# Thirteen state-space output products half in rounded pieces, and ten tiles of the last attention passes summed by GpSimd

## The chip, the cores and the metric

One Trainium2 chip, one core of it. The kernel is one program, written with explicit engine queues and semaphores: TensorE (PE), VectorE (DVE), ScalarE (ACT), GpSimd (POOL), and SyncE (SP), which issues every DMA. The metric is the device time of one execution in microseconds, the median of several runs.

## What is computed

A two-layer latent model in float32. The state x is 128 tokens of 512 features; a context of 2048 tokens is read twice. Each layer adds three parts to x: cross attention, a sequence mixer, and a feed-forward part. Layer 0: cross attention with 32 heads of 128 and 4 key heads, over 2048 + 128 keys; latent attention; three experts. Layer 1: cross attention with 32 heads and 8 key heads over 2048 keys; a state-space mixer; a feed-forward part with signed weights.

```python

# cross attention (layer 1)
scores = jnp.einsum('blkgd,bmkd->bkglm', q, k) * scale
attn = jax.nn.softmax(scores, axis=-1)
o = jnp.einsum('bkglm,bmkd->blkgd', attn, v).reshape(B, L, NHEAD * HDIM)
return o @ Wo + bo
...

# state-space mixer: 128 heads of 64, one chunk of 128 tokens
hBC = jax.nn.silu(causal_conv4(proj))            # heads, B, C
Y = (Y_diag + Y_off).reshape(b, s, H, P) + hs * D[None, None, :, None]
g = y * jax.nn.silu(gate)
gg = g.reshape(b, s, G, INTER // G)              # 8 groups of 1024
gg = gg * jax.lax.rsqrt(jnp.mean(gg * gg, axis=-1, keepdims=True) + EPS)
out = gg.reshape(b, s, INTER) * norm_w
return jnp.einsum('bsi,oi->bso', out, out_proj_w)
```

The last line is the output product: 8192 inner features into 512.

## The kernel before

**Rounded pieces.** A float32 product can be made plainly or in three passes over rounded pieces (type float32r): an operand a is split into hi = round(a) and lo = a - hi, and hi*hi + hi*lo + lo*hi is accumulated. The helper `three_passes` issues the three. The keys, queries, values of some groups and the gate of the state-space stage are made this way; the output products are plain.

**Cross attention.** `attention_plan` writes out one list of steps, and every engine walks it in order and does its own part. A pass g (of 8) handles four heads: for each key tile of 128 (17 in layer 0, 16 in layer 1) the scores (S, TensorE), their copy to SBUF (KEEP, ScalarE) and running maximum (MAX, VectorE), then, one pass later, the subtraction of the maximum (SUB, VectorE), the exponential (EXP, ScalarE), the sum over tiles (SUM, GpSimd) and the product with the values (PV, TensorE). In the last pass (g = 7) there are no new scores. There GpSimd sums the first `POOL_TILES` = 12 tiles into `total`; VectorE sums the further ones into bank 0 (ACC, the first takes two tiles, issued behind a SUB), adds `total` (TOTAL) and the last tile (ALL), which gives `top`. The copy of the heads out of PSUM is HOLD (ScalarE). SUMT is four transposes of `top` on TensorE, INV a reduction and reciprocal on VectorE. WO j is the output product of head j (TensorE) and XADD j adds it, divided by the sum, to x (VectorE). The results of WO and SUMT in the last pass go to three work banks in turn, each in the order of the plan; a step waits until the bank it gets has been read. GpSimd goes on to the next part's work when its sums are done. The plan ends, for the last pass, with HOLD, ALL, WO 0, SUMT, INV, XADD 0, and then WO j, XADD j for j = 1 to 3. After layer 0 follow the layer norm and the latent attention, whose weights `m_wo` come in eight loads, the later ones issued when TensorE has used an earlier one; after layer 1 the layer norm and the state-space stage.

**State-space stage.** Sixteen blocks of 512 inner features (4 tiles of 128). Each engine has its own order, and in the steady part one iteration i is:

- TensorE (`ssm_pe`): `turn_out(i-1)` four transposes of the gated result, `conv_proj(i+6)`, `mix_heads(i)`, `out_proj(i-1)`, `heads_turned(i+1)`, `gate_proj(i+1)` twelve rounded passes of 512 columns, the last four of them with the pieces `gate_lo`.
- ScalarE (`ssm_act`): `gate_tanh(i)`, `outputs_turned(i-1)` (the transposes to `s_gT`, scaled by `norm_w`), `split_gate(i+1)` (rounds the weights into `gate_hi`, two instructions), `conv_tanh(i+5)`, `conv_first(i+6)`, half of `decays(i+2)`, `hs_copy(i+1)`, `square(i)`, the other half of the decays with one exponential.
- GpSimd (`ssm_pool`): a reciprocal root in every second iteration, `split_gate(i+1)` (four subtractions for `gate_lo`), `skip(i+1)`.
- VectorE (`ssm_dve`): `taps(i+5)` of the convolution (12 instructions), `gate(i)`, `silu(i+5)`, `finish(i)`, `stream(i+1)`, `mix(i+1)`, and in every second iteration `accumulate`, which adds two blocks' output to x.
- SyncE: weights of 1 MB each into a ring of `NSLOT` = 8 slots (`s_w`), in the order conv, output, gate of each iteration, each issued when the item eight places ahead of it has been used (`s_used`).

All output products accumulate in bank 0, two blocks at a time.

## Time and profile before

| | |
|---|---|
| three runs | 1178.1, 1178.96 (median), 1180.19 us |
| profiled execution | 1179.72 us, span 1177.9 us |
| busy in the span | TensorE 1142.3 (97%), VectorE 748.1 (64%), ScalarE 646.8 (55%), GpSimd 551.0 (47%) |
| state-space blocks in steady state | about 977 to 1138 us of the span |
| last pass of attention | layer 0 about 370 to 397, layer 1 about 902 to 928 |

In the rows below, L1720 is line 1720 of the kernel. A row of a timeline begins with its start and its duration in us; x8 is the number of instructions merged in it (a plain float32 product is two, a rounded pass one), and in square brackets stands the idle time of the engine ahead of it and what ended that. TensorE's records overlap, since its ends are modelled, so distances from start to start are read there and not durations. A row of the chain begins with start and share of the chain in us. Lines: L1720 output product, L1685, L1686 and L1690 gate passes, L1710 transposes of the gated result, L1674 those of the heads, L1857 and L1948 the gate's rounding and its subtractions, L1816 the exponential of the decays, L1823 the copy of the heads, L1989 taps, L812 PV, L834 WO, L516 first rounded pass, L1061 TOTAL, L823 SUMT, L1071 the reduction of INV, L1083 XADD, L468 the layer norm's last step, L1251 its transposes in the latent attention.

### The profile page before, as it was taken

How to read it: one execution, taken by the hardware profiler on the slowest of the kernel's cores; microseconds unless marked ns; L12 is line 12 of the kernel's file. 1: busy time of each engine (PE TensorE's matmuls, PEld its weight loads, DVE VectorE, ACT ScalarE, POOL GpSimd, SP SyncE). 2: the span in 40 equal slices, each digit the busy share in tenths (PEclk: the TensorE clock that was granted, in tenths of full speed). 3: DMA queues.
4: the chain of work that ended last, by engine and by line, in shares of the span. 5: the costliest groups of instructions: out<-in, count | busy, mean ns of one | idle time of the engine just before them, and what ended most of it. 6: DMA issues, size and time to landing. Idle time of an engine off the chain costs nothing.

```text
span 1177.9 us, 17410 instructions
## 1 busy us (share of the span) xinstructions
PE 1142.3 (97%) x5975; PEld 859.1 (73%) x5975; DVE 748.1 (64%) x1371; ACT 646.8 (55%) x1305; POOL 551.0 (47%) x453
## 2 busy tenths in 40 slices
PE   8999999999999898999999999999999989999998
PEld 6966768976664466796788689778965587877875
DVE  5376695457677583447645764575466587887784
ACT  5355564545555373236544645455444478887872
POOL 0054765745556200005673757367645445565561
PEclk9999999999999999999999999999999999999999
DMA  8012032022014763201202120212018297888820
GB/s 298 1 37 72 9 99 72 1 72 63 19 36 150 272 229 118 72 10 55 72 10 63 39 79 10 72 30 70 10 36 293 72 326 270 294 315 281 306 90 10
DMA packets 73328, 130.52 MB, mean 111 GB/s; under 512 B 6279, under 2 KB 17034, under 8 KB 72986
## 3 DMA queue, kind: packets, MB, share of 16 engines
q1 hardware_dynamic: 73242, 129.41, 32.7%
q8 instruction: 49, 0.80, 0.3%
q14 instruction: 37, 0.30, 0.1%
HBM read 129.07 MB, written 0.33 MB: 110 GB/s over the span
## 4 chain that ended last, share of the span: by engine, by line
PE 89%; DVE 5%; ACT 3%; issue 2%; DMA 1%; SPq 0%; POOL 0%; POOLq 0%; DVEq 0%; ACTq 0%
PE banks L812 14%; PE banks L516 14%; PE banks L517 14%; PE banks L518 14%; PE banks L1663 5%; PE banks L834 5%; PE banks L727 5%; PE banks L1720 4%; PE banks L1700 2%; PE banks L1685 1%; PE banks L1686 1%; PE banks L1690 1%; PE banks L1460 1%; PE banks L1477 1%; DVE s_conv L1989 1%
## 5 line engine op out<-in xcount | busy, mean ns | idle before, releaser
L1103 POOL TENSOR_TENSOR total<-total,scores 128x512 f32<-128x512 f32 x239 | 311.3, 1303 | 62.7 <-ACT scores L909 47.2
L1028 DVE TENSOR_TENSOR top<-top,banks 128x512 f32<-128x512 f32 x248 | 170.3, 687 | 212.9 <-ACT scores L904 210.2
L904 ACT ACTIVATE scores<-banks 128x512 f32<-128x512 f32 x264 | 157.2, 595 | 223.1 <-PE banks L518 216.2
L812 PE MATMUL banks<-scores,values 128*128 128x512 f32 x398 | 198.8, 593 | 2.5 <-ACT scores L909 2.5
L909 ACT ACTIVATE scores<-scores 128x512 f32<-128x512 f32 x264 | 165.2, 629 | 56.9 <-DVE scores L1044 54.0
L1044 DVE TENSOR_TENSOR scores<-scores,banks 128x512 f32<-128x512 f32 x264 | 176.2, 679 | 1.5 <-PE banks L786 1.5
L516 PE MATMUL banks<-q_hi,k_hi 128*128 128x512 f32 x264 | 156.9, 594 | 1.9 <-DVE q_lo L938 1.2
L1100 POOL COPY total<-scores 128x512 f32<-128x512 f32 x16 | 9.8, 612 | 236.4 <-ACT scores L909 236.4
L1948 POOL TENSOR_TENSOR gate_lo<-s_w,gate_hi 128x512 fp32r<-128x512 f32 x64 | 93.4, 1492 | 51.1 <-ACT gate_hi L1857 51.1
L516 PE MATMUL banks<-wv_hi,ctx_hi 128*128 128x256 f32 x392 | 112.6, 287 | 1.2 <-DVE wv_lo L938 1.2
L518 PE MATMUL banks<-wv_hi,ctx_lo 128*128 128x256 f32 x392 | 110.9, 283 | 0.0
L517 PE MATMUL banks<-wv_lo,ctx_hi 128*128 128x256 f32 x392 | 110.9, 283 | 0.0
L517 PE MATMUL banks<-q_lo,k_hi 128*128 128x512 f32 x264 | 104.1, 394 | 0.0
L812 PEld LDWEIGHTS banks<-scores,values 128*128 128x128 f32 x398 | 74.8, 189 | 39.3 <-issue 14.3
L518 PE MATMUL banks<-q_hi,k_lo 128*128 128x512 f32 x264 | 103.4, 392 | 0.0
L516 PE MATMUL banks<-ctx_hi,wk_hi 128*128 128x512 f32 (+1 forms) x208 | 93.5, 449 | 1.1 <-DVE ctx_lo L559 1.1
L516 PEld LDWEIGHTS banks<-q_hi,k_hi 128*128 128x128 f32 x264 | 49.9, 189 | 46.4 <-issue 30.7
L518 PE MATMUL banks<-ctx_hi,wk_lo 128*128 128x512 f32 (+1 forms) x208 | 79.6, 383 | 0.0
L517 PE MATMUL banks<-ctx_lo,wk_hi 128*128 128x512 f32 (+1 forms) x208 | 79.4, 382 | 0.0
L516 PEld LDWEIGHTS banks<-wv_hi,ctx_hi 128*128 128x128 f32 x392 | 74.9, 191 | 4.3 <-DVE wv_lo L938 1.6
L517 PEld LDWEIGHTS banks<-wv_lo,ctx_hi 128*128 128x128 f32 x392 | 75.0, 191 | 2.7 <-issue 1.0
L1663 PE MATMUL banks<-xlnT,s_w 128*128 128x128 f32 x640 | 75.8, 278 | 0.3 <-ACT xlnT L496 0.3
(302 smaller groups left out, 2185.4 us busy)
## 6 DMA issues: line engine op xcount, KB each, us to landing
s_w<-s_in SPq DMA_DIRECT2D x36, 1024.0 KB, 6.8
ring<-Wq SPq DMA_DIRECT2D x64, 256.0 KB, 4.3
ring<-Wo SPq DMA_DIRECT2D x64, 256.0 KB, 2.8
s_w<-s_out SPq DMA_DIRECT2D x16, 1024.0 KB, 5.7
m_wo<-m_wo SPq DMA_DIRECT2D x8, 1024.0 KB, 7.5
s_acum<-acum_rows SPq DMA_DIRECT2D x16, 512.0 KB, 6.6
e_w<-e_w SPq DMA_DIRECT2D x6, 1024.0 KB, 11.2
ring<-Wk SPq DMA_DIRECT2D x12, 256.0 KB, 3.9
```

What stands on the lines that cost most here:

```text
L516: pe.matmul(dst, w_hi, m_hi, start=start and n == 0, stop=False)
L517: pe.matmul(dst, w_hi, m_lo, start=False, stop=False)
L518: mm = pe.matmul(dst, w_lo, m_hi, start=False, stop=stop and n == len(pairs) - 1)
L727: mm = pe.matmul(dst[:, h * P:(h + 1) * P], w[c][:, h * P:(h + 1) * P], xlnT[:, c, :], start=(c == 0), stop=(c == 3))
L812: pe.matmul(banks[:, OUT_BANKS[g % 2], :], values[:, tile, kv * P:(kv + 1) * P], scores[:, u % SLOTS, :], start=(tile == 0), stop=(tile == ...
L904: nc.scalar.activation(scores[:, u % SLOTS, :], banks[:, u % SCORE_BANKS, :], ACT.Copy).then_inc(self.sem("s_kept"), 1)
L909: nc.scalar.activation(s, s, ACT.Exp).then_inc(self.sem("exps"), 1)
L1028: ins = nc.vector.tensor_tensor(top[:], top[:], s, ALU.max)
L1044: nc.vector.tensor_tensor(s, s, banks[:, MAX_BANK, :], ALU.add).then_inc(self.sem("subs"), 1)
L1103: ins = nc.gpsimd.tensor_tensor(total[:], total[:], s, ALU.add)
L1663: mm = pe.matmul(banks[:, conv_bank(m), t * P:(t + 1) * P], w[:, c, t * P:(t + 1) * P], xlnT[:, c, :], start=(c == 0), stop=(c == 3))
L1948: ins = nc.gpsimd.tensor_tensor(gate_lo[:, c, :], s_w[:, n % NSLOT, c, :], gate_hi[:, c, :].bitcast(F32), ALU.subtract)
```

## The change

Two parts. In the state-space stage the output products of blocks 0 to 12 are made half plainly (feature tiles 0 and 1) and half in rounded pieces (tiles 2 and 3). ScalarE writes tiles 2 and 3 of the scaled transposes rounded, VectorE makes their rests from PSUM (`rests_turned`), ScalarE rounds half of the output weights (`out_hi`, one instruction of 128x1024), and GpSimd subtracts it in place in the ring slot (`out_lo`, two of 128x512). TensorE waits for the two new steps between the plain and the rounded half, and ahead of `turn_out` for the rests of two blocks before. In the last pass of both attentions `POOL_TILES` goes from 12 to 10, and SUMT and INV stand ahead of WO 0. The rest are semaphore bookkeeping (three of the carriers in `STEPS`) and places in SBUF: a few small tensors now share the space of `s_acum`, which the loads into it allow.

```diff
-POOL_TILES = 12
+POOL_TILES = 10
...
-            plan += [("HOLD", g), ("ALL", g), ("WO", g, 0), ("SUMT", g), ("INV", g), ("XADD", g, 0)]
+            plan += [("HOLD", g), ("ALL", g), ("SUMT", g), ("INV", g), ("WO", g, 0), ("XADD", g, 0)]
...
+ROUNDED_OUTPUTS = 13
...
@@ turn_out(b), TensorE @@
                 if b >= 2:
                     pe.wait_ge(*reach("s_gT_ready", b - 1))
+                    pe.wait_ge(*reach("s_gT_rest", min(b - 1, ROUNDED_OUTPUTS)))
...
@@ out_proj(b), TensorE @@
-                for t in range(4):
+                plain = 2 if b < ROUNDED_OUTPUTS else 4
+                for t in range(plain):
                     mm = pe.matmul(banks[:, 0, :], s_gT[:, b % 2, t, :], w[:, t, :],
                                    start=(b % 2 == 0 and t == 0), stop=(b % 2 == 1 and t == 3))
-                mm.then_inc(sem("s_used"), 1)
+                if plain == 4:
+                    mm.then_inc(sem("s_used"), 1)
+                    return
+                pe.wait_ge(*reach("out_lo", b + 1))
+                pe.wait_ge(*reach("s_gT_rest", b + 1))
+                rests = out_lo[:, s_item["O", b] % NSLOT]
+                three_passes(pe, banks[:, 0, :], [(rounded_gT[:, b % 2, t, :], gT_rest[:, b % 2, t - 2, :],
+                                                   out_hi[:, t - 2, :], rests[:, t, :]) for t in (2, 3)],
+                             start=False, stop=(b % 2 == 1)).then_inc(sem("s_used"), 1)
...
@@ outputs_turned(b), ScalarE @@
-                    ins = nc.scalar.activation(s_gT[:, b % 2, t, :], banks[:, 1 + b % 2, t * P:(t + 1) * P],
+                    ins = nc.scalar.activation((s_gT if t < 2 or b >= ROUNDED_OUTPUTS else rounded_gT)[:, b % 2, t, :], banks[:, 1 + b % 2, t * P:(t + 1) * P],
...
+            def split_out(b):
+
+                n = s_item["O", b]
+                act.wait_ge(*reach(f"s_w_in{n % NSLOT}", (n // NSLOT + 1) * 16))
+                if b:
+                    act.wait_ge(*reach("s_used", s_item["O", b - 1] + 1))
+                nc.scalar.activation(out_hi[:], s_w[:, n % NSLOT, 2:4, :], ACT.Copy).then_inc(sem("out_hi"), 1)
...
@@ ScalarE, end of iteration i @@
                     decays(i + 2, range(4, 8))
+                if i < ROUNDED_OUTPUTS:
+                    split_out(i)
...
+            def split_out(b):
+
+                n = s_item["O", b]
+                pool.wait_ge(*reach("out_hi", b + 1))
+                for t in range(2):
+                    ins = nc.gpsimd.tensor_tensor(out_lo[:, n % NSLOT, 2 + t, :], s_w[:, n % NSLOT, 2 + t, :],
+                                                  out_hi[:, t, :].bitcast(F32), ALU.subtract)
+                ins.then_inc(sem("out_lo"), 1)
...
@@ GpSimd, end of iteration i @@
                     skip(i + 1)
+                if i < ROUNDED_OUTPUTS:
+                    split_out(i)
...
+            def rests_turned(b):
+
+                dve.wait_ge(*reach("s_gT_ready", b + 1))
+                if b >= 2:
+                    dve.wait_ge(*reach("s_used", s_item["O", b - 2] + 1))
+                for t in (2, 3):
+                    ins = nc.vector.scalar_tensor_tensor(
+                        gT_rest[:, b % 2, t - 2, :], banks[:, 1 + b % 2, t * P:(t + 1) * P],
+                        s_nw[:, 4 * b + t:4 * b + t + 1], rounded_gT[:, b % 2, t, :].bitcast(F32),
+                        ALU.mult, ALU.subtract)
+                ins.then_inc(sem("s_gT_rest"), 1)
...
@@ VectorE, iteration i @@
                     gate(i)
+                if 1 <= i <= ROUNDED_OUTPUTS:
+                    rests_turned(i - 1)
                 if i + 1 < N_BLOCK:
                     silu(i + 5)
```

## Rows read from the trace of the kernel before

**Rows 1.** The page: busy share of TensorE, and its chain by engine.
```profile
PE 1142.3 (97%) x5975; PEld 859.1 (73%) x5975; DVE 748.1 (64%) x1371; ACT 646.8 (55%) x1305; POOL 551.0 (47%) x453
...
PE 89%; DVE 5%; ACT 3%; issue 2%; DMA 1%; SPq 0%; POOL 0%; POOLq 0%; DVEq 0%; ACTq 0%
```

**Rows 2.** Table by stretch (us, busy and instructions per engine, clock, DMA share, GB/s): one state-space block.
```profile
1014.20:1026.60 12.40, 12.40 (x78) 9.89 (x77) 9.51 (x21) 9.90 (x26) 7.44 (x6) 1.00 0.85 297
```

**Rows 3.** Chain that ended last (start us, us, what): state-space blocks.
```profile
1014.27 0.91 PE banks L1690 x4
...
1020.92 3.49 PE banks L1720 x8
1026.69 0.92 PE banks L1690 x4
```

**Rows 4.** Timeline of TensorE (start us, us, engine, line): attention of layer 1.
```profile
652.87 1.02 PE L812 MATMUL banks<-scores,values 128*128 128x512 f32 x2
653.73 1.02 PE L834 MATMUL banks<-ring,heads 128*128 128x512 f32 x2
654.18 0.79 PE L516 MATMUL banks<-q_hi,k_hi 128*128 128x512 f32 x1
...
655.28 1.02 PE L812 MATMUL banks<-scores,values 128*128 128x512 f32 x2
```

**Rows 5.** Timeline of ScalarE in one state-space block.
```profile
1014.88 1.06 ACT L1816 ACTIVATE s_decay<-s_decay 128x1024 f32<-128x1024 f32 x1
...
1017.33 2.03 ACT L1857 ACTIVATE gate_hi<-s_w 128x1024 fp32r<-128x1024 f32 x2
...
1024.88 0.60 ACT L1823 ACTIVATE s_hs<-banks 128x512 f32<-128x512 f32 x1 [2.46 <-PE banks L1674]
```

**Rows 6.** GpSimd: timeline of the same block, and one line's durations (ns min/median/max).
```profile
1015.62 0.55 POOL L477 TENSOR_TENSOR s_var<-s_var,minus_half 128x1 f32<-128x1 f32 x1 [1.42 <-DVE s_var L2048]
...
1018.49 5.85 POOL L1948 TENSOR_TENSOR gate_lo<-s_w,gate_hi 128x512 fp32r<-128x512 f32 x4 [2.32 <-ACT gate_hi L1857]
...
L1948 POOL TENSOR_TENSOR gate_lo<-s_w,gate_hi x64: 1266/1290/1747, 934.0 to 1146.8; 128x512 fp32r<-128x512 f32 x64
```

**Rows 7.** Timeline of VectorE in the same block.
```profile
1015.45 3.41 DVE L1989 SCALAR_TENSOR_TENSOR s_conv<-banks,s_cw,s_conv 128x127 f32<-128x127 f32 x12
...
1025.52 0.69 DVE L2010 TENSOR_TENSOR s_xch<-banks,s_dt 128x512 f32<-128x512 f32 x1 [2.30 <-ACT s_hs L1823]
```

**Rows 8.** Timeline of the end of layer 1's cross attention.
```profile
920.81 0.70 DVE L1061 TENSOR_TENSOR banks<-total,banks 128x512 f32<-128x512 f32 x1 [1.83 <-POOL total L1103]
...
921.63 1.10 PE L834 MATMUL banks<-ring,heads 128*128 128x512 f32 x2 [0.73 <-issue]
...
922.57 0.60 PE L823 MATMUL banks<-const,top 128*128 128x128 f32 x4
...
923.20 0.69 DVE L1071 TENSOR_REDUCE stat<-banks 128x4 f32<-128x512 f32 x1 [0.98 <-PE banks L823]
...
925.00 1.99 PE L834 MATMUL banks<-ring,heads 128*128 128x512 f32 x4 [0.98 <-DVE x L1083]
...
926.17 1.64 DVE L1083 SCALAR_TENSOR_TENSOR x<-banks,stat,x 128x512 f32<-128x512 f32 x2 [0.34 <-PE banks L834]
```

**Rows 9.** End of layer 0's attention: timeline, then the chain.
```profile
388.37 0.69 DVE L1061 TENSOR_TENSOR banks<-total,banks 128x512 f32<-128x512 f32 x1 [0.65 <-POOL total L1103]
...
390.97 0.60 PE L823 MATMUL banks<-const,top 128*128 128x128 f32 x4
...
394.93 1.64 DVE L1083 SCALAR_TENSOR_TENSOR x<-banks,stat,x 128x512 f32<-128x512 f32 x2 [0.34 <-PE banks L834]
...
399.02 0.55 DVE L468 TENSOR_SCALAR rows<-x,ln 128x512 f32<-128x512 f32 x1
...
400.26 0.59 PE banks L1251 x4
...
401.98 7.47 DMA m_wo<-m_wo
```

More of the change, by code:

```diff
@@ L257 @@
 ROUNDED = ((3,), (1, 3, 5))
+ROUNDED_OUTPUTS = 13
 ROUNDED_VALUE_STEPS = (2, 5, 7, 9, 11, 13, 15, 17, 19)
 STEPS = {
+    "query_steps": [("x_q_hi", 16), ("out_hi", 13)],
+    "query_rests": [("x_q_lo", 16), ("s_gT_rest", 13)],
+    "sum_steps": [("x_sums", 251), ("out_lo", 13)],
     "piece_steps": [("x_hi", 82), ("s_hs_ready", 16)],
@@ L414, in build @@
         s_w = place("s_w", [P, NSLOT, DC, D])
+        out_lo = place("out_lo", [P, NSLOT, DC, D], F32R, at=shared)
+        acum_base = where[0]
         s_acum = place("s_acum", [P, 3, 8, P])
@@ L426, in build @@
         s_g = place("s_g", [TOK, 2, 512])
+        gT_base = where[0]
         s_gT = place("s_gT", [P, 2, DC, TOK])
+        rounded_gT = place("rounded_gT", [P, 2, DC, TOK], F32R, at=gT_base)
         s_sq = place("s_sq", [TOK, 512])
@@ L432, in build @@
         gate_lo = place("gate_lo", [P, DC, D], F32R)
+        out_hi = place("out_hi", [P, 2, D], F32R)
+        gT_rest = place("gT_rest", [P, 2, 2, TOK], F32R)
         s_bT = place("s_bT", [P, 8, TOK])
@@ L439, in build @@
         s_acumT = place("s_acumT", [P, TOK])
-        s_row = place("s_row", [1, 3 * 128])
+        s_row = place("s_row", [1, 3 * 128], at=acum_base)
         s_nw = place("s_nw", [P, 64])
@@ L450, in build @@
         f_bias = place("f_bias", [TOK, D])
-        f_xs = place("f_xs", [P, DC, TOK])
-        f_hi = place("f_hi", [P, DC, TOK], F32R)
-        f_r = place("f_r", [TOK, 24])
-        f_rT = place("f_rT", [8, TOK])
+        f_xs = place("f_xs", [P, DC, TOK], at=acum_base)
+        f_hi = place("f_hi", [P, DC, TOK], F32R, at=acum_base + 2048)
+        f_r = place("f_r", [TOK, 24], at=acum_base + 4096)
+        f_rT = place("f_rT", [8, TOK], at=acum_base + 4608)
         f_os = place("f_os", [TOK, D], at=y_base)
```

## The prediction, made before the change was run

> **What bounds the kernel now.** I read the page's busy shares first, then its chain that ended last: TensorE is busy 97% of the span and carries 89% of the chain [rows 1]. So a microsecond taken from TensorE counts, where the engine is really in line there. The second view is the table by stretch, one stretch for each block of the state-space stage: TensorE is busy for all 12.40 us of a block, VectorE and ScalarE for 9.5 to 9.9, GpSimd for 7.4, and the DMA queues move 297 GB/s at a share of 0.85 [rows 2]. The third is the chain in that stage: the last gate pass of one block ends at 1014.27 + 0.91 = 1015.18, that of the next at 1026.69 + 0.92 = 1027.61, so a block takes 12.42 us, and nothing but TensorE stands between [rows 3]. The other engines fit under that; the question of this change is whether they still fit. The last view is the timeline of the end of each cross attention, where TensorE is not the bound but a ladder of VectorE and TensorE steps.
>
> **Output products, on TensorE.** A plain float32 product of 512 columns is two records. An output product of four of them takes 3.49 us in the chain [rows 3], 0.87 each. The price of both kinds stands in one stretch of the attention timeline: from the plain product at 652.87 to that at 655.28 there are two plain ones and three rounded passes, and a plain pair of records alone steps by 653.73 - 652.87 = 0.86 [rows 4]. So 2.41 - 1.72 = 0.69 for three rounded passes, 0.23 each, the switch from plain to rounded included. The row of the first rounded pass there shows 0.79 us, but the sum of starts has no room for it, so I take no price for the switch. The change replaces two of four plain products (1.72 to 1.74) by six rounded passes (6 x 0.23 = 1.38): 0.35 us less, with 0.33 to 0.38 for rounding and 0.30 if a switch cost 0.05. Thirteen blocks: 13 x 0.35 = 4.55 us (3.9 to 4.9). The three blocks left plain, 13 to 15, stand where TensorE waits for ScalarE and VectorE at the end of the stage, and nothing is added there.
>
> **The same on ScalarE.** The new rounding of 128x1024 elements is half of what the gate's rounding takes for two, 2.03 / 2 = 1.01 us, once in a block. It is queued behind the last exponential of the decays (1014.88 + 1.06 = 1015.94), and ahead of the gate's tanh, the scaled transposes, the gate's rounding, the convolution's tanh and its first tap; all of these come 1.0 us later. ScalarE then waited 2.46 us for the next heads' transposes [rows 5]. That wait takes the 1.01 and the 0.35 by which TensorE comes sooner, and 1.1 is left. Its own waits are met: the weights were issued over a block earlier, and the product before has read its buffer. Nothing for the sum. Writing half the scaled transposes rounded changes no duration that I can see: the gate's rounding and the exponential, both 128x1024, differ by 0.03.
>
> **On GpSimd.** Two more subtractions a block, of the kind of the gate's: 5.85 / 4 = 1.46 us each, single ones between 1.27 and 1.75 [rows 6]. They start when the rounding lands, 1015.94 + 1.01 = 1016.95, and end at 1019.9. The product needs them after its plain half, 1020.92 + 1.72 = 1022.6: 2.7 to spare. Behind them are queued the 0.55 us root (every second block) and the gate's four subtractions, which used to start at 1018.49: now 1020.4 to 1026.3. The gate's third pass reads the last two pieces 0.46 after it begins at 1026.69, less the 0.35: 1026.8. So 0.5 is left where 2.8 was. This is the narrowest margin of the change, 1.0 in the blocks without the root. Price in the sum: nothing; if the cover is gone, all that the subtractions are late goes on each block.
> Two of the gate's four subtractions came out longer than 1.29 because VectorE worked beside them. The Trainium skill's page "SBUF — State Buffer", section "Who interferes with whom", says why: a VectorE instruction with two SBUF inputs and a GpSimd instruction that reads SBUF block one another for a whole instruction, and one with at most one SBUF input does not. By that rule the added VectorE operation (one input in PSUM) and the taps (the same) leave the two new subtractions alone, and they would take 1.29 each, ending 0.3 sooner; the sum would be the same.
>
> **On VectorE.** Two more 128x128 operations with PSUM input, like the taps: 3.41 / 12 = 0.28 each, 0.57 a block. They follow the taps, which end at 1018.86, and the gate's operation; the scaled transposes, which end about where ScalarE begins the gate's rounding (1017.33, now 1018.3), are there by then. The silu behind them waits for the convolution's tanh anyway, and that stands behind the gate's rounding, which ends at 1019.36 + 1.0 [rows 5]. So the chain from silu on is 1.0 later and meets a wait of 2.30 us for the next heads [rows 7], of which 0.95 is left. In the blocks where VectorE also accumulates the output it starts its taps a microsecond later; some 0.5 is left there. Nothing for the sum. The new wait on TensorE ahead of the output's transposes asks for a step one block old.
>
> **DMA.** The same bytes in 12.07 instead of 12.42 us are 306 GB/s for 297, share 0.88 [rows 2]. Each block's weights are issued eight items, over two blocks, ahead. Nothing.
>
> **The end of layer 1's attention.** GpSimd sums ten tiles, so it ends two steps of about 1.3 us (like those of [rows 6]) sooner and no longer holds the total, for which VectorE waited 1.83 us. VectorE sums two more tiles, 0.70 each like the total. The total can start at 920.81 - 1.83 + 1.40 = 920.4, 0.4 sooner, and the last sum ends at 921.8 in place of 922.2. The softmax subtractions that the two sums now precede come later by what these take, some 2 us for the last tile; TensorE's value products stand in a queue behind theirs in that view without a stop, its last one starting about 920, and by my estimate the last exponential is there some 0.4 us before. If it were not, the copy of the heads (HOLD) would slip by what is missing. The transposes used to wait for the first output product (921.63 to 922.5) and started at 922.57; moved ahead of it they start at 921.95, and the reduction 0.6 sooner than 923.20, at 922.6. The first addition ended just ahead of the product at 925.00, which waited for it, so it began at 924.2, 1.0 behind the reduction; now at 923.6. The second gain is in the banks: three work banks go round. Before, products 2 and 3 reused the banks of product 0 and of the transposes, and product 2 waited until 925.00 for it. Now product 2 takes the transposes' bank, free since the reduction; the four products run from 922.4 to 925.9, and four additions of 0.82 from 923.6 end at 926.9. Before they ended at 926.17 + 1.64 = 927.81 [rows 8]. Saved 0.9 (0.5 to 1.2). This passes whole into the layer norm that follows.
>
> **The end of layer 0's attention.** Seventeen tiles, so VectorE has one sum more and waited only 0.65: with 1.40 more work the total comes 0.75 later, the last sum at 390.55. The transposes start at 390.7 against 390.97, 0.3 sooner, because the product no longer stands ahead. TensorE's four products end at 390.7 + 0.45 + 3.44 = 394.6, 1.0 sooner than 395.6 (the addition at 394.93 waited for product 2, and product 3 is 0.86 behind that, less some 0.15 from engine to engine), and the additions, no longer held by banks, end 0.5 to 1.0 sooner than 396.57. What follows is TensorE in line up to the transposes at 400.26, whose input was 0.7 early (399.02 + 0.55), so 1.0 passes. Then a 7.47 us weight load stands in the chain, issued when the products ahead of it are through [rows 9], so it moves with them: 1.0. The bound below is 0, if the load's rate and not its start decides; above 1.15.
>
> **The sum.** 4.55 + 0.9 + 1.0 = 6.45 us. The profiled execution took 1179.72 us with a span of 1177.9; its span becomes 1171.4. The median of the three runs is 1178.96, 0.76 below that execution, so the forecast is 1178.96 - 6.45 = 1172.5. The bounds of the terms give 3.9 + 0.5 + 0 = 4.4 to 4.9 + 1.2 + 1.15 = 7.25, or 1174.6 to 1171.7.
>
> **Rivals.**
> 1. GpSimd becomes the bound of the blocks (slower). Each of its six subtractions at the longest that the trace has, 1.75 [rows 6]: 1016.95 + 3.5 + 0.55 + 7.0 = 1028.0, 1.2 late; net of the 0.35 that is +0.85 in blocks with the root and +0.3 in the others, 0.6 x 13 = 7.5, less 1.9 from the attention: 1184.5. The point: (1026.8 - 1016.95 - 0.55) / 6 = 1.55 us a subtraction. For it: the margin is 0.5, and the gate's subtractions move towards VectorE's 128x1024 mix. Against: four in a row took 1.46 each even beside two such VectorE operations. The skill's lock is the rule that would bring this about. 5%.
> 2. Something else paces the blocks at 12.4 us: the DMA queues at 297 GB/s, or ScalarE if its slack is used up by waits that the shift opens. Then only the attention gains: 1178.96 - 1.9 = 1177.1. Against: no wait of TensorE in a block now, and loads over two blocks ahead. 5%.
> 3. The change doesn't do what it says on TensorE: a rounded group behind plain products costs a switch of 0.4, as the 0.79 us record suggests. 13 x (0.35 - 0.40) = -0.65, and 1177.7. Against: the starts in [rows 4]. 4%.
> 4. The attention's ends give nothing, since VectorE has 1.4 more to do in each: 1174.4. 10%, inside the range.
>
> **How the numbers follow.** The forecast with its bounds has 76%, rival 4 has 10%, the others 14% together. The range reaches over rival 4 and part of a half-hidden GpSimd: 1171.0 to 1176.0. A difference under 0.2% (2.4 us) can't be told from none here. Faster by more: 76 + 10 and part of rivals that come out halfway, 0.88. Same: rivals 2 and 3, less that part, 0.07. Slower: rival 1, 0.05.
>
> **What would show it.** Right: 12.07 us from block to block in the chain, and 3.14 for the output product in place of 3.49; ScalarE's wait ahead of the heads' copy at 1.1; no idle TensorE ahead of the gate's third pass; VectorE without a wait for GpSimd ahead of the total; the last two output products of a layer right behind the first two. Wrong: a wait of TensorE for the gate's subtractions (rival 1), TensorE busy for less than the whole block with the weights or ScalarE as releaser (rival 2), an output product of 3.4 or more without a wait (rival 3), the last addition of a layer at its old distance from the last value product (rival 4).

## The result and the profile after

The kernel after took 1169.56 us (median of four runs, 1166.27 to 1170.73), against 1179.58 (1178.1 to 1181.22) for the kernel before beside it: a ratio of 0.9917, with a 95% interval of 0.9896 to 0.9937. The forecast was 1172.5 with a range of 1171.0 to 1176.0. So the kernel became faster, as forecast, but by more, and its time lies 1.4 us below the range.

The page of the profiled execution after (1169.38 us in all), its busy shares and its chain by engine, answers to [rows 1]:

```profile
span 1167.6 us, 17563 instructions
...
PE 1132.1 (97%) x6001; PEld 861.3 (74%) x6001; DVE 759.2 (65%) x1401; ACT 658.7 (56%) x1318; POOL 583.1 (50%) x475
...
PE 86%; DVE 7%; ACT 3%; issue 2%; DMA 1%; SPq 0%; POOL 0%; POOLq 0%; DVEq 0%; ACTq 0%
```

TensorE is busy for 10.2 us less and still 97% of the span. VectorE gained 11 us of work, ScalarE 12 and GpSimd 32, and only VectorE's share of the chain rose.

**A block of the state-space stage.** The chain that ended last (start, us, what) answers to [rows 3]:

```profile
995.96 0.91 PE banks L1700 x4
...
1002.62 1.77 PE banks L1732 x4
1004.39 0.23 PE banks L526
1004.62 0.23 PE banks L527
1004.85 0.23 PE banks L528
...
1008.05 0.91 PE banks L1700 x4
```

From third gate pass to third gate pass 12.09 us, where it was 12.42; the whole stretch of thirteen blocks, from 971.75 to 1128.92, took 157.17 us, and before, from 977.01 to 1138.47, 161.46. The output product is now 1.77 for the plain half (L1732) and six rounded passes of 0.23 (three of them shown), 3.15 us for 3.49. The first rounded pass follows 1.77 behind the start of the plain half: no switch is paid. The table by stretch answers to [rows 2]:

```profile
1008.05:1020.14 12.09, 12.09 (x79) 10.29 (x79) 9.41 (x23) 10.86 (x26) 9.40 (x8) 1.00 0.86 299
1020.14:1032.22 12.08, 12.08 (x79) 10.28 (x79) 10.87 (x25) 10.96 (x26) 10.94 (x8) 1.00 0.88 308
```

TensorE is busy for all of the block, at the full clock. ScalarE has 1.1 to 1.2 us left, VectorE and GpSimd the same in the blocks where they are busiest. Their work in that first block, from the timeline (start, us, engine, line, operation, idle time ahead of it and what ended it), answers to [rows 5 to 7]:

```profile
1009.62 1.04 ACT L1886 ACTIVATE out_hi<-s_w 128x1024 fp32r<-128x1024 f32 x1
1010.74 2.51 POOL L1987 TENSOR_TENSOR out_lo<-s_w,out_hi 128x512 fp32r<-128x512 f32 x2 [2.71 <-ACT out_hi L1886]
1013.21 0.61 DVE L2089 SCALAR_TENSOR_TENSOR gT_rest<-banks,s_nw,rounded_gT 128x128 fp32r<-128x128 f32 x2
1013.71 5.91 POOL L1978 TENSOR_TENSOR gate_lo<-s_w,gate_hi 128x512 fp32r<-128x512 f32 x4
1018.33 0.60 ACT L1843 ACTIVATE s_hs<-banks 128x512 f32<-128x512 f32 x1 [1.20 <-PE banks L1684]
1018.96 0.69 DVE L2051 TENSOR_TENSOR s_xch<-banks,s_dt 128x512 f32<-128x512 f32 x1 [1.74 <-ACT s_hs L1843]
1019.97 1.07 PE L1700 MATMUL banks<-gate_lo,xT_hi 128*128 128x512 f32 x4
```

The rounding takes 1.04 us and leaves ScalarE 1.20 of its 2.46 us wait. The gate's four subtractions end at 1013.71 + 5.91 = 1019.62, and the third gate pass, which begins at 1019.97 and needs the last two pieces 0.46 later, at 1020.43: 0.8 us to spare in a block with the root.

**The ends of the attention.** First the timeline of layer 1's, which answers to [rows 8]:

```profile
915.93 0.69 DVE L1071 TENSOR_TENSOR banks<-total,banks 128x512 f32<-128x512 f32 x1
...
917.50 0.63 PE L833 MATMUL banks<-const,top 128*128 128x128 f32 x4 [0.93 <-DVE top L1077]
...
917.96 3.60 PE L844 MATMUL banks<-ring,heads 128*128 128x512 f32 x8
...
919.16 3.40 DVE L1093 SCALAR_TENSOR_TENSOR x<-banks,stat,x 128x512 f32<-128x512 f32 x4
```

VectorE no longer waits for GpSimd ahead of the total (1.83 us before). TensorE now idles ahead of the transposes, 0.93 us, where it idled 0.73 ahead of the first output product and 0.98 ahead of the third. The four output products run in one piece of 3.60 us, and the four additions end at 922.56, 5.06 behind the start of the transposes; before it was 927.81 - 922.57 = 5.24, and 6.18 behind the first output product at 921.63. The end of layer 0, as in [rows 9], shows the same ladder, with 1.16 us of idle TensorE ahead of the transposes, and behind it the load:

```profile
388.43 0.63 PE L833 MATMUL banks<-const,top 128*128 128x128 f32 x4 [1.16 <-DVE top L1077]
388.90 3.60 PE L844 MATMUL banks<-ring,heads 128*128 128x512 f32 x8
390.09 3.40 DVE L1093 SCALAR_TENSOR_TENSOR x<-banks,stat,x 128x512 f32<-128x512 f32 x4
```
```profile
392.50 1.51 PE banks L1195 x14
...
398.73 7.54 DMA m_wo<-m_wo
```

**Where the 10.3 us between the two profiled spans lie.** I laid the two chains beside each other and read where their distance grows. Blocks: 13 x (12.42 - 12.09) = 4.3. End of layer 0: 1.1. The first products of the latent attention stand at 392.50, before at 395.75, and of these 3.25 us 0.44 (start of the kernel) and 1.68 (a fall of the clock, below) are older. End of layer 1: 0.9; the projection begins at 926.88, before at 932.12, and 4.34 of these 5.24 are older. The steps of the prediction thus give 6.3 in this pair. The other 4.0 are in no edit: 0.44 at the start of the kernel; 1.7, 1.3 and 1.7 at three places (near 368, 447 and 901) where the profile before has a stretch of 3.4 us at TensorE's lower clock and the one after has not; some 0.7 in the last blocks; less twice 0.9 where the profile after is the slower one.

Two of these clock places in the table by stretch, of before and then of after (the clock granted is the number ahead of the last two, 1.00 is 2.4 GHz, 0.5 is 1.2 GHz):

```profile
366.00:372.00 6.00, 4.35 (x12) 2.24 (x13) 5.17 (x9) 2.31 (x4) 1.46 (x2) 0.73 0.81 261
895.00:905.00 10.00, 8.15 (x27) 4.38 (x27) 7.09 (x13) 4.51 (x8) 2.18 (x3) 0.83 1.04 387
```
```profile
366.00:372.00 6.00, 4.78 (x17) 2.54 (x18) 5.22 (x10) 2.18 (x5) 1.88 (x2) 1.00 0.89 269
895.00:905.00 10.00, 8.15 (x28) 4.04 (x27) 8.30 (x14) 4.17 (x7) 4.37 (x4) 1.00 1.05 386
```

And TensorE's own rows at the first of these places, in the timeline of before:

```profile
366.87 0.63 PE L779 MATMUL banks<-const,top 128*128 128x128 f32 x4 [1.06 <-DVE top L1028]
368.28 0.67 PE L786 MATMUL banks<-const,stat 128*128 128x128 f32 x4 [0.78 <-DVE stat L1036]
368.77 3.58 PE L834 MATMUL banks<-ring,heads 128*128 128x512 f32 x4
```

After:

```profile
366.44 0.63 PE L789 MATMUL banks<-const,top 128*128 128x128 f32 x4 [1.06 <-DVE top L1038]
367.85 0.65 PE L796 MATMUL banks<-const,stat 128*128 128x128 f32 x4 [0.79 <-DVE stat L1046]
368.34 1.88 PE L844 MATMUL banks<-ring,heads 128*128 128x512 f32 x4
```

TensorE had idled for 1.06 and 0.78 us in both, in code that the change doesn't touch; in one of the two executions the clock fell behind that and four records took 3.58 us in place of 1.88. Whether this belongs to the change or to the execution is the question of the experiments.

### The profile page after: what moved, and what is told of

Same layout as the page of the kernel before. It is cut to its first block, busy times and chain, and to the rows that moved or that the text cites. A ratio compares the mean times of both kernels' runs of the same rounds, so it can differ in the third digit from the quotient of the medians.

```text
span 1167.6 us, 17563 instructions
## 1 busy us (share of the span) xinstructions
PE 1132.1 (97%) x6001; PEld 861.3 (74%) x6001; DVE 759.2 (65%) x1401; ACT 658.7 (56%) x1318; POOL 583.1 (50%) x475
## 4 chain that ended last, share of the span: by engine, by line
PE 86%; DVE 7%; ACT 3%; issue 2%; DMA 1%; SPq 0%; POOL 0%; POOLq 0%; DVEq 0%; ACTq 0%
PE banks L526 15%; PE banks L527 15%; PE banks L528 14%; PE banks L822 12%; PE banks L1673 5%; PE banks L737 5%; PE banks L844 4%; PE banks L1732 2%; PE banks L1710 2%; DVE scores L1054 1%; PE banks L1695 1%; PE banks L1696 1%; PE banks L1700 1%; PE banks L1470 1%; PE banks L1487 1%
## 5 line engine op out<-in xcount | busy, mean ns | idle before, releaser
L1113 POOL TENSOR_TENSOR total<-total,scores 128x512 f32<-128x512 f32 x235 | 305.2, 1299 | 59.6 <-ACT scores L919 44.7
```

The lines of the kernel that those rows point to most:

```text
L1113: ins = nc.gpsimd.tensor_tensor(total[:], total[:], s, ALU.add)
```

## The experiments

The measured times in one table, all in us; each ratio is to the kernel before on the same chip in the same rounds. "Clock" is the mean granted clock of TensorE over all executions of the row, as a part of 2.4 GHz.

| kernel | median (range), executions | ratio, 95% | clock |
|---|---|---|---|
| before again | 1178.35 (1174.05 to 1181.12), 12 | 1.0013 [0.9999, 1.0027] | 0.9932 |
| after again | 1168.23 (1166.25 to 1170.65), 6 | 0.9935 [0.9919, 0.9950] | 0.9952 |
| after, third | 1170.69 (1168.77 to 1172.62), 6 | 0.9946 [0.9929, 0.9962] | 0.9942 |
| after, fourth | 1167.25 (1164.97 to 1172.65), 7 | 0.9933 [0.9907, 0.9958] | 0.9950 |
| state-space part only | 1172.76 (1168.90 to 1175.01), 9 | 0.9962 [0.9946, 0.9979] | 0.9940 |
| attention part only | 1173.72 (1169.22 to 1176.49), 12 | 0.9974 [0.9960, 0.9987] | 0.9952 |
| ten tiles only | 1177.38 (1173.03 to 1182.43), 12 | 0.9989 [0.9973, 1.0005] | 0.9941 |
| new order only | 1175.35 (1170.73 to 1177.74), 12 | 0.9972 [0.9957, 0.9986] | 0.9952 |
| before, end of last pass filled | 1177.78 (1175.34 to 1182.75), 12 | 1.0000 [0.9983, 1.0017] | 0.9932 |
| before, state-space start filled | 1174.93 (1171.21 to 1177.45), 12 | 0.9989 [0.9972, 1.0007] | 0.9948 |
| new order, state-space start filled | 1172.08 (1169.84 to 1175.31), 12 | 0.9969 [0.9953, 0.9986] | 0.9961 |
| before, four places filled | 1173.29 (1171.79 to 1174.84), 6 | 0.9954 [0.9936, 0.9972] | 0.9987 |
| after, four places filled | 1167.91 (1166.78 to 1170.14), 6 | 0.9909 [0.9891, 0.9927] | 0.9965 |
| the same again | 1165.32 (1163.00 to 1166.72), 6 | 0.9905 [0.9882, 0.9928] | 0.9982 |
| after, GpSimd + 2.3 a block | 1187.90 (1183.20 to 1191.69), 4 | 1.0091 [1.0065, 1.0117] | 0.9920 |
| after, GpSimd + 0.7 a block | 1169.95 (1168.63 to 1171.73), 4 | 0.9942 [0.9923, 0.9960] | 0.9952 |

### Both kernels again

No edit in either.

> The kernel before once more, unchanged, for the spread of its own executions. Theory A (the change itself is worth 6.3 us, and the other 4 us of the first comparison came from TensorE's clock: three stretches of 3.4 us at 1.2 GHz that the profiled execution of before had near 369, 447 and 901 us, and that of after had not, 1.7 us each): the executions of one and the same kernel differ by steps of about 1.7 us, those with a lower mean granted clock are the longer ones, and the median over these runs lies at 1176 to 1180. Rival B (the change moves something that makes before lose 10 us in each execution, clock included): all executions of before lie within 1 us of 1179.5, all with the mean clock near 0.991.

> The changed kernel once more, unchanged. Theory A: spread of 3 to 4 us with the clock, median 6 to 8 us below that of before in the same runs (1169 to 1172), ratio about 0.994 to 0.995 with its interval reaching 0.992. Rival B: again 10 us below, ratio 0.9915, with no execution above 1171.

The same kernel spreads over 7 us. With the runs of the kernel before that stand beside the others, it was executed 102 times here beyond the first comparison: median 1177.5, mean 1177.3, from 1171.4 to 1183.1. The kernel after, 23 times in all: median 1168.9, mean 1169.0, from 1165.0 to 1172.7. The change is worth 8.3 (means) to 8.7 us (medians). So rival B, a fixed 10 us in each execution, is out; but 8.3 is also more than the 6.3 that theory A gives to the change. The 1178.96 that the forecast started from is 1.4 above the median of the 102. It can be how three executions out of such a spread fell; but all four executions of before in the first comparison were at 1178.1 or above, which 40% of the 102 are, so a somewhat longer time in those rounds isn't excluded.

What makes the spread is seen where each execution's span is set against its mean clock. Within each kernel with at least nine executions the time falls by 0.7 to 1.1 us for each 0.001 of clock; I take 0.85, near the middle. One stretch of 3.4 us at half speed in 1170 us is 3.4 x 0.5 / 1170 = 0.0015 of the mean. Such a stretch costs 1.7 us, so 0.001 would be 1.17 us where TensorE is in line all the time, above what the executions give. A clock of 0.9938 (the mean over the 102) is some four such stretches in an execution, and one of 0.9950 somewhat over three. The profiles show them at the same few places, each behind idle time of TensorE (near 368, 445, 900, 955, 970 and at the end), but not all in each execution.

### One part alone

The state-space part only is the kernel after without the two edits of the attention. The attention part only is these two edits to the kernel before; two further runs have each of them by itself:

```diff
-POOL_TILES = 12
+POOL_TILES = 10
...
-            plan += [("HOLD", g), ("ALL", g), ("WO", g, 0), ("SUMT", g), ("INV", g), ("XADD", g, 0)]
+            plan += [("HOLD", g), ("ALL", g), ("SUMT", g), ("INV", g), ("WO", g, 0), ("XADD", g, 0)]
```

> Only the state-space part: thirteen output products half in rounded pieces; the attention's last pass is that of before. From block to block 12.09 us in the chain for 12.42. Theory A: 13 x 0.33 = 4.3 us below before, plus or minus 2 by the clock's steps. Rival B: if the part gives more than TensorE's saving in the blocks, 7 us or more.

> Only the attention part: ten tiles summed by GpSimd, the transposes of the sums ahead of the first output product; the state-space stage is that of before. Theory A: 1.1 + 0.9 = 2.0 us below before, plus or minus 2 by the clock's steps; the sum of this run's gain and the state-space part's is 6.3. Rival B: 4 us or more, for instance since the shorter idle time of TensorE at the layer's end keeps its clock up.

> Of the attention part only the count: GpSimd sums ten tiles, the first output product still stands ahead of the transposes. Theory A, from the traces: in layer 1 the last sum comes 0.4 sooner, but the transposes wait for the output product, so 0 to 0.1; in layer 0 the last sum comes 0.75 later and the transposes with it, so 0 to -0.2. In all 0 to 0.3 slower, the same as before within the noise. Rival C (the count is what gained in the attention part): 1 us or more faster.

> Of the attention part only the order: the transposes of the sums and their reduction ahead of the first output product, GpSimd still sums twelve tiles. Theory A: most of the attention part's gain, since the third product no longer waits for the first addition: layer 1 0.3 + 0.3 us (the transposes right behind the last sum, no wait for a bank), layer 0 about 1.0 + 0.3; in all 1.5 to 2.2 below before, steps of the clock aside. Rival C: nothing without the ten tiles.

The state-space part gives 1172.76 - 1176.89 = -4.1 beside its own runs of before, for -4.55 in the sum and -4.3 in the trace. The attention part gives -3.2, more than the 1.9 of the sum; the tiles alone -0.6, which can't be told from nothing; the new order alone -2.6. The column of clocks says where the surplus is: leaving aside the filled ones and the one with 2.3 us more on GpSimd, every kernel with the new order stands at 0.9942 to 0.9952, those without it at 0.9932 to 0.9941. Over all executions of before, the state-space part and the tiles (123) the mean is 0.9938, with a standard error of 0.0002; over those of after, the attention part and the order (47) 0.9950, with 0.0003. The difference is 0.0012, or 0.8 of a fall in an execution. Rounds differ too (one and the same filled kernel stands at 0.9965 and at 0.9982 below), so the comparison within the same rounds counts: there it is 0.0015, 0.0015, 0.0007 and 0.0006 in the four sets, 0.0013 together with a standard error of 0.0003. The first two sets are those in which it was noticed; the later ones, with the pair of filled kernels below, give 0.0010 with 0.0005.

Set to one clock (mean time plus 0.85 us for each 0.001 above 0.995), the kernels stand at 1176.2 (before), 1171.5 (state-space part), 1173.7 (attention part), 1176.1 (tiles), 1175.2 (order) and 1168.9 (after). At equal clock the change is worth 7.3 us: 4.7 and 2.5, which add up. The other 1.0 is the clock, as far as the price holds: with 0.7 to 1.17 us for each 0.001 the two are 7.5 and 0.8 to 7.0 and 1.3.

The two edits of the attention don't add up: 0.1 and 1.0 us at equal clock (0.5 and 1.4 against before in their own rounds), but 2.5 together. The profiles show why. From the start of the last run of value products (the last 20 records of them in layer 1, the last 22 in layer 0) to the next part's first product, in us:

| | before | tiles only | order only | both |
|---|---|---|---|---|
| layer 1 | 20.07 | 20.07 | 20.25 | 19.16 |
| layer 0 | 16.15 | 15.90 | 14.93 | 15.03 |

In layer 0 the new order does nearly all of it. In layer 1 neither edit helps alone: with twelve tiles on GpSimd the total is late, and the transposes wait for it. The timeline of the new order only:

```profile
918.93 0.70 DVE L1061 TENSOR_TENSOR banks<-total,banks 128x512 f32<-128x512 f32 x1 [3.23 <-POOL total L1103]
920.49 0.63 PE L823 MATMUL banks<-const,top 128*128 128x128 f32 x4 [2.01 <-DVE top L1067]
```

So the 0.6 us that the expectation gave to layer 1 for the order alone did not come (0.2 us were lost), and the 0.9 of layer 1 belongs to the two edits together.

### Is it the idle time at the end of the last pass?

The first theory was that TensorE's clock falls behind the two gaps that the old order has, 0.73 us ahead of the first output product and 0.98 to 1.33 ahead of the third. (The new order has one gap, ahead of the transposes: 1.16 us in layer 0, and 0.93 or, with twelve tiles, 2.01 in layer 1.) The kernel before with throw-away products ahead of the first and the third output product, which add nothing to the result:

```diff
+                        if e[1] == GROUPS - 1 and j in (0, 2):
+                            pe.wait_ge(self.sem("subs"), t.at("subs"))
+                            keep_busy(pe, MAX_BANK, 1, 256 if j == 0 else 512)
```

> The kernel before, with two dummy products of TensorE in the last pass of each attention: one of 256 columns ahead of output product 0, one of 512 ahead of product 2, where TensorE waited 0.7 and 1.0 us. What it tells apart: over 34 executions with the new order the mean granted clock is 0.9952, over 82 without it 0.9937. Theory E (the idle time that the new order removes at the end of the attention is what costs the clock): the mean clock rises to about 0.995 and the median falls by about 1.2 us below before. Rival F (the clock has it from elsewhere): clock 0.9937, time that of before or up to 0.3 us more.

> The changed kernel once more, beside before. Theory A: mean clock 0.995, median 7.5 to 8.5 us below before in these runs (6.7 us of steps, 1.2 of clock), ratio about 0.993 to 0.9935. Rival B: 10 us below again, 0.9915.

Nothing: a ratio of 1.0000 and a clock of 0.9932 where 0.995 was expected, with a standard error of 0.0005, though the gaps shrank from 0.73 and 1.33 us to 0.30 and 0.47 in layer 0, and from 0.73 and 0.98 to 0.30 and none in layer 1. This theory fell.

### Or the start of the state-space stage?

Two throw-away products behind `conv_proj(4)` (the first of the C weights) and two behind the first heads' mixing, in the kernel before and in the one with only the new order:

```diff
             conv_proj(4)
+            keep_busy(pe, 0, 2)
...
+                if i == 0:
+                    keep_busy(pe, 0, 2)
```

> The kernel before with throw-away TensorE products at two places alone, where TensorE stood idle just ahead of a stretch at 1.2 GHz in most profiles: after the first convolution projection and after the first heads' mixing of the state-space stage (profiles show falls at 953 to 973 us). The products add nothing to the result. Theory F (the higher mean clock that the new order of the attention ends brings, 0.9951 against 0.9937, is falls saved at the start of the state-space stage): this kernel reaches the same clock as the next one, 0.9955 or more both, and the two differ by the 1.4 us of the new order's own work alone. Theory G (the falls that the new order saves stand elsewhere): the clock rises here too, by 0.001, but stays 0.001 below the next one's, and the two differ by 2.3 us.

> The same throw-away products, in the kernel that has only the new order of SUMT, INV and WO 0. Theory F: mean clock as in the run before it (within 0.0004), time 1.4 us less. Theory G: mean clock 0.001 higher, time 2.3 us less than the run before it.

The fill does its work. The table by stretch, of before:

```profile
950.00:960.00 10.00, 7.47 (x55) 6.97 (x54) 9.89 (x26) 8.77 (x20) 5.87 (x4) 0.96 0.85 270
960.00:976.00 16.00, 14.10 (x98) 13.48 (x97) 11.63 (x29) 10.96 (x30) 1.78 (x2) 0.82 1.03 374
```

Of before with the start filled:

```profile
950.00:960.00 10.00, 9.18 (x69) 7.83 (x68) 9.86 (x27) 8.00 (x17) 5.87 (x4) 1.00 0.91 298
960.00:976.00 16.00, 15.87 (x119) 14.01 (x118) 13.25 (x31) 13.46 (x36) 2.09 (x2) 1.00 1.03 377
```

The clock is whole there. But the distance between the two kernels stays: 0.9948 and 0.9961 of clock, 1174.93 and 1172.08 us. With twelve executions each the standard errors of these distances are 0.0008 and 0.7 us, so 2.85 us tells the expected 2.3 from 1.4 only weakly. As far as these runs go, the falls that the new order saves are neither behind the gaps at the end of the last pass nor at the start of the state-space stage. The places left are those near 368 and 900, ahead of the changed lines, the one near 445, in the latent attention and so behind the changed end of layer 0, and the last microseconds. The kept profiles in which 445 isn't filled hint at that one: a fall stands there in five of six with the old order and in three of nine with the new one, which would be enough for 0.0012; near 368 and 900 they are about alike. These are too few profiles to show it, no run filled this place alone, and the cause stays open.

### What the clock is worth

The kernels before and after with throw-away products at the last boundary between passes of both attentions, in the last steps of the latent attention (`m_w2` are its matrices, not the experts'), and at the start of the state-space stage (the piece for the first two; the third is shown above):

```diff
+                        if e[1] == GROUPS - 1:
+                            pe.wait_ge(self.sem("subs"), t.at("subs"))
+                            keep_busy(pe, MAX_BANK, 1)
...
+                if n in (QUADS - 1, QUADS):
+                    pe.wait_ge(*reach("m_w2_ready", QUADS))
+                    keep_busy(pe, 4, n - QUADS + 2)
```

> The changed kernel with dummy products of TensorE where it idled for 0.5 to 2.5 us ahead of the stretches at 1.2 GHz: in the last boundary of each attention, in the last steps of the latent attention (3 of them), ahead of the products of B and C (2) and behind the first heads' product (2) in the state-space stage. They add nothing to the result. Theory A (the clock falls after such idle time, and every fall costs some 1.7 us): mean granted clock over the executions 0.997 to 0.999 for 0.995, spread under 2 us, median 2 to 4 us below the changed kernel: about 1165. Rival D (the falls come at random, whatever the engine does, or the dummies delay what they precede): clock and median unchanged or worse.

> The same dummy products in the kernel before. Theory A: the granted clock rises from 0.9936 to about 0.998 and the median falls by 3 to 5 us, to 1172 or 1173; its distance to the changed kernel with the same dummies is then the change without the clock's share: 6.3 to 7 us. Rival B (the change gains more than its steps show, the clock apart): a distance of 8 us or more.

> The kernel after with throw-away products at all the places (the last attention boundary, two expert matrices, the start of the state-space stage) once more, beside the kernel after on the same chip. If the clock is what they buy, 2 us less than the next run (0.002 of clock at 0.85 us for 0.001); if the first result was chance, the same within 0.5 us.

> The kernel after, in the same rounds: 8.3 us below the kernel before (ratio 0.993), mean clock 0.995. Its distance to the kernel before is the whole worth of the change as all runs so far show it; a distance near 6.5 would bring the working of the prediction back.

The kernel before gains 4.7 us in its own rounds by it (ratio 0.9954) and its executions lie within 3 us of each other. The kernel after with it is the fastest version of all, 0.9909 and 0.9905 of before in two sets of rounds, 1.9 us under the kernel after beside it in the second (3.0 by the means, with a standard error of 1.3). At equal clock nothing is left of either gain: 1176.5 against 1176.2, and 1168.5 against 1168.9. Between the two filled kernels 1173.29 - 1167.91 = 5.4 us are left, at a clock that is 0.0022 higher in the filled kernel before; with 0.85 us for each 0.001 that is 7.3, the same as above. The 5.4 as it stands is below both distances that were expected (6.3 to 7, or 8 and more). In the profiles the difference of the clocks is at one place: behind the state-space stage the filled kernel after has 6.8 us at the lower clock (from about 1155), the filled kernel before 3.4 (from about 1164).

### The margin on GpSimd

Rival 1 said that GpSimd becomes the bound at 1.55 us a subtraction, with 0.5 us of margin. Three subtractions more of 128x256 in each block, and then one, written to a spare tile:

```diff
                 pool.wait_ge(*reach("out_hi", b + 1))
+                for k in range(3):
+                    if 3 * b + k:
+                        pool.wait_ge(sem("spare"), 3 * b + k)
+                    nc.gpsimd.tensor_tensor(spare[:], s_w[:, n % NSLOT, 0, 0:256], out_hi[:, 0, 0:256].bitcast(F32),
+                                            ALU.subtract).then_inc(sem("spare"), 1)
```

> The changed kernel with three more GpSimd subtractions of 128x256 in each of the thirteen blocks, ahead of the two for the output weights, some 0.75 us each, 2.2 us in all; they write a spare tile. It tells whether GpSimd's margin is where it was worked out: the gate's subtractions end about 0.8 us before TensorE reads the last of them in blocks with the root, 1.4 in the others. Theory A: 2.2 less the margin is late in each block, so 1.4 and 0.8, a mean of 1.1 x 13 = 14 us slower than the changed kernel (10 to 18), with TensorE waiting for the gate's subtractions. Rival G (the margin is larger, or TensorE's order takes it up): under 5 us.

> The same with one subtraction of 128x256 a block, 0.75 us. Theory A: inside the margin of 0.8 and 1.4: nothing, within the noise of the changed kernel, block to block still 12.09 us. Rival G': if the margin is 0.5 or less in the blocks with the root, 0.25 x 7 = 1.7 us or more, with a wait of TensorE for the subtractions in every second block.

With one: no effect. Blocks still step by 12.1 us, from 1019.01 to 1031.15 in its chain, and the four subtractions of the gate begin at 1013.28, end at 1019.20 and are needed at 1019.01 + 0.46:

```profile
1006.92 0.91 PE banks L1701 x4
1019.01 0.97 PE banks L1701 x4
1031.15 0.91 PE banks L1701 x4
```
```profile
1009.61 0.73 POOL L1990 TENSOR_TENSOR spare<-s_w,out_hi 128x256 f32<-128x256 f32 x1 [1.14 <-ACT out_hi L1887]
1010.29 2.52 POOL L1993 TENSOR_TENSOR out_lo<-s_w,out_hi 128x512 fp32r<-128x512 f32 x2
...
1013.28 5.92 POOL L1979 TENSOR_TENSOR gate_lo<-s_w,gate_hi 128x512 fp32r<-128x512 f32 x4
```

0.27 us is left of 0.8, for 0.73 put in, so the margin was as read, within 0.2 us. With three, the view of the waits (engine and line, what it waited for: us in total, times, longest) and the timeline show the rival as it was described, TensorE standing ahead of the gate's third pass:

```profile
PEld banks L1701 <- POOL gate_lo L1979: 13.9, 8, 2.3
PE banks L1701 <- POOL gate_lo L1979: 10.9, 6, 1.9
```
```profile
1055.46 2.35 POOL L1990 TENSOR_TENSOR spare<-s_w,out_hi 128x256 f32<-128x256 f32 x3 [0.50 <-ACT out_hi L1887]
...
1060.24 6.90 POOL L1979 TENSOR_TENSOR gate_lo<-s_w,gate_hi 128x512 fp32r<-128x512 f32 x4
...
1067.19 0.74 PE L1701 MATMUL banks<-gate_lo,xT_hi 128*128 128x512 f32 x2 [1.78 <-POOL gate_lo L1979]
```

2.35 us put in, less 0.8 of margin in blocks with the root and 1.4 (0.8 and the root's 0.56) in the others, are 1.55 and 0.95 a block, and over thirteen blocks 12 to 20 us; measured were 1187.90 - 1170.69 = 17.2 over the kernel after beside it. The clock is lower too, 0.9920: in this run's profile it fell four times within the blocks, where it doesn't fall in the profile of after, so a part of the 17 is that.

## Why the prediction was right on the edits' own work and wrong in its sum

**Output products.** 0.35 us a block was forecast, 0.33 came: 4.3 for 4.55 in the trace, 4.1 by the medians of the run of that part alone. 12.07 from block to block was written down, 12.09 is in the chain. The plain half takes 1.77 where 1.74 was taken; the six passes at 0.23 and the missing switch came as read from [rows 4], so rival 3 is out.

**ScalarE, VectorE, GpSimd, DMA.** ScalarE's wait shrank to 1.20 (1.1 forecast), VectorE's to 1.74 (0.95 forecast), GpSimd keeps 0.8 where 0.5 was worked out. Most of VectorE's surplus is one instruction, the last of its `silu` (it writes `s_chan`), which took 0.92 us here and 1.63 in the block of [rows 7]. The new subtractions took 1.27 to 1.29 us each, not 1.46. This agrees with the rule of the Trainium skill in "SBUF — State Buffer", section "Who interferes with whom", as VectorE had no operation with two SBUF inputs beside them. The other side of the rule can't be read so plainly: in the attention's key preparation one VectorE subtraction of two SBUF operands took 1.79 us (after, at 561.84) where the same line took 0.68 (before, at 566.28), and GpSimd was summing beside it in both. The DMA share of a block is 0.86 to 0.88. Rivals 1 and 2 are out (no wait of TensorE in a block), and the two runs with more GpSimd work show that the working of rival 1 had the right place and nearly the right point.

**The ends of the attention.** Layer 0: 1.1 for 1.0. Layer 1: 0.9 for 0.9 in this pair of profiles. At equal clock the attention part measures 2.5 for 1.9, and only with both edits together, as the forecast had them. The waits went as written: none for GpSimd ahead of the total, the last two output products right behind the first two. Rival 4 is out. The first addition starts 1.0 behind the reduction, as worked out, and each takes 0.85, not 0.82. That VectorE has 1.4 us more to sum costs nothing that a run could tell.

**The step that failed is "The sum" and the range made from it.** It took the median of three executions of before as that kernel's level, let the edits' own work be all that differs, and took the bounds of the terms for those of the result (1171.7 at the lower end, widened only to 1171.0). Three things were left out. The level: 1178.96 is 1.4 above the median of 102 further executions. A part of the change that is no term of the sum: 1.0 us (0.8 to 1.3 by the price taken) goes with a higher mean clock, 0.9950 for 0.9938, which stands with the new order of the three steps and whose cause stays open. And 7.3 us at equal clock stand against the sum's 6.45 (6.3 in the profiled pair): 0.9 us more, where the 95% interval of that difference is 0.5 to each side and the price of the clock can take 0.4 of it, with no place that I could show; a pair of profiles has 0.9 us losses at two places of unchanged code, so a single pair can't settle it. Taken off the forecast's start, they leave 1178.96 - 1.4 - 1.0 - 0.9 - 6.45 = 1169.2; the median of after over all its executions is 1168.9, and the first four came out at 1169.56. The range of 5 us was narrower than the spread of one and the same kernel (1171.4 to 1183.1 for before).

The profile did show it: the table by stretch of before has 3.4 us at 1.2 GHz behind short idle times in the midst of the kernel. I read these as part of the kernel, not as something that is there in one execution and gone in the next.

## What to carry to other kernels

Where TensorE is busy 97% of the span, a part worked out from records of the same shape in the same kernel came true within 0.1 us a place and 0.3 us over thirteen blocks here, and an engine's margin can be read off by the last piece that is needed and when. But the level from which it is subtracted is a spread: count the stretches at the lower clock in the profile, price each from the same line at both clocks (here 1.7 us), and widen the range by one or two of them on both sides, more where the change moves idle time of TensorE. Where such falls stand behind short idle times, a few throw-away products in them can be worth as much as a rewritten product: 4.7 us on the kernel before and some 2 us on the kernel after for four places, against 4.1 for the rounded output products; at the end of the last pass they were worth nothing. And two edits that look independent can need each other: here the ten tiles and the new order gave nothing alone in layer 1, and 0.9 us together.

## What the runs showed of the hardware that was not expected

- The same four records of a 512-column plain product took 3.58 us in one execution and 1.88 in another (L834 and L844 above), with the same idle times ahead, 1.06 and 0.78 us. The stretch at 1.2 GHz was 3.4 us long, or 6.8, in all profiles but for the last of the kernel, and costs about 1.7 us where TensorE is in line.
- The mean granted clock of a kernel, over dozens of executions, shifted by 0.0012 with a new order of three steps at the end of each attention. Filling the gaps of the old order didn't bring this (0.9932), and filling the start of the state-space stage left the distance as it was (0.9948 and 0.9961). Its cause stays open.
- GpSimd's subtraction of 128x512 took 1.27 to 1.29 us beside VectorE operations with one operand in PSUM, and the one of 128x256 0.73.
